# Causal mask of a self-attention moved from TensorE into VectorE's pass for maxima, with the steps of the loop turned

## What was changed

In the causal attention the two mask products of the scores go, and VectorE's two reductions become two passes `tensor_tensor_reduce`, each of which adds the mask, now 256 columns wide in the pack, and takes the minimum of the negated sum; what it writes as a full tile (`unread`) is read by nobody. The two mask products of the transposed scores become one product of 256 columns, whose right side is the identity read twice. For both attentions the steps are turned: `LAG` is 9 instead of 8, and `weighted`, the transposition of the maxima, the shift of the queries and the division stand one or two steps later in their engines' orders.

```diff
-LAG = 8
+LAG = 9
@@ TensorE
                         last = mm(out[:, u * T:u * T + keys], held[:, u * P:(u + 1) * P], keys_of[:, 0:keys],
-                                  start=True, stop=not a.causal)
-                        if a.causal:
-                            last = mm(out[:, u * T + keys - P:u * T + keys], identb[:, :], causalb[:, :], start=False, stop=True)
+                                  start=True, stop=True)
...
                         last = mm(out[:, at:at + T - later], keys_of[:, k * P:(k + 1) * P], queries[:, later:T],
-                                  start=True, stop=not a.causal)
-                        if a.causal:
-                            last = mm(out[:, at:at + P], causalb[:, :], identb[:, :], start=False, stop=True)
+                                  start=not (a.causal and k), stop=not a.causal)
+                    if a.causal:
+
+                        last = mm(out.rearrange("p (k t) -> p k t", k=2)[:, :, 0:P], causalb[:, :],
+                                  identb[:, :].unsqueeze(1).broadcast_to([P, 2, P]), start=False, stop=True)
...
-                        if j == 0 and 0 <= it - 3 < H:
+                        if j == 1 and 0 <= it - 3 < H:
                             weighted(it - 3)
-                        if j == 1 and it >= 7 and (it - 7) % G == 0:
+                        if j == 2 and it >= 7 and (it - 7) % G == 0:
                             result_turned((it - 7) // G)
...
-                        if j == 2 and 0 <= it - 1 < H:
+                        if j == 3 and 0 <= it - 1 < H:
                             maxima_turned(it - 1)
-                        if j == 2 and 0 <= it - 3 < H:
+                        if j == 3 and 0 <= it - 3 < H:
...
                             back_to_tokens(it - 3)
@@ ScalarE
-                        if j == 1 and 0 <= it - 3 < H:
+                        if j == 2 and 0 <= it - 3 < H:
                             empty_weighted(it - 3)
-                        if j == 1 and it >= 7 and (it - 7) % G == 0:
+                        if j == 2 and it >= 7 and (it - 7) % G == 0:
                             result_ready((it - 7) // G)
@@ VectorE
                     if a.causal:
-                        v.tensor_reduce(nm[:, group % 2, 0, j:j + 1], scores[:, 0:P], AX.X, ALU.max, negate=True)
-                        last = v.tensor_reduce(nm[:, group % 2, 1, j:j + 1], scores[:, T:2 * T], AX.X, ALU.max, negate=True)
+                        if n >= 4:
+                            a.wait(dve, "max_ready", n - 3)
+                        for u in range(2):
+                            keys = T if u else P
+                            last = v.tensor_tensor_reduce(unread[:, n % 4, u * P:u * P + keys], scores[:, u * T:u * T + keys],
+                                                          col("a", "causal")[:, T - keys:T], -1.0, -MASKED, ALU.add, ALU.min,
+                                                          nm[:, group % 2, u, j:j + 1])
...
-                for it in range(H + 3):
+                for it in range(H + 4):
                     for j in range(HG):
                         if it < H:
                             maxima(HG * it + j)
-                        if j == 2 and 0 <= it - 1 < H:
+                        if j == 3 and 0 <= it - 1 < H:
                             shifted_queries(it - 1)
-                        if j == 3 and 0 <= it - 3 < H:
-                            divided(it - 3)
+                        if j == 1 and 0 <= it - 4 < H:
+                            divided(it - 4)
```

More of the change, by code:

```diff
@@ L64 @@
 LAYOUT = {
-    "a": [("ident", P), ("headmask", H), ("slot", HG), ("shift", HG), ("causal", P), ("la0", D), ("lb0", 3 * D), ("w0", 3 * D),
+    "a": [("ident", P), ("headmask", H), ("slot", HG), ("shift", HG), ("causal", T), ("la0", D), ("lb0", 3 * D), ("w0", 3 * D),
           ("bq0", 1), ("bk0", 1), ("bv0", D)],
@@ L223, in decoder @@
         rec = area(2, 2 * HG)
+        unread = area(4, T + P)
         area = Area()
@@ L1470, in context_operands @@
             def context_operands():
-                activation(laterb[:, :], col("a", "causal"), ACT.Copy, scale=-1.0).then_inc(constants, 1)
+                activation(laterb[:, :], col("a", "causal")[:, P:T], ACT.Copy, scale=-1.0).then_inc(constants, 1)
                 act.wait_ge(sf["w1_split"], 1 + SORTED)
@@ L1511, in _ @@
             activation(identb[:, :], ident, ACT.Copy).then_inc(constants, 1)
-            activation(causalb[:, :], col("a", "causal"), ACT.Copy).then_inc(constants, 1)
+            activation(causalb[:, :], col("a", "causal")[:, P:T], ACT.Copy).then_inc(constants, 1)
             act.wait_ge(constants, CONSTANTS)
@@ L1912, in experts @@
                 v.tensor_copy(onesb[:, :], ones[:, 0:P])
-                v.tensor_scalar(before_of[:, :], col("a", "causal"), 0.0, None, ALU.is_lt)
+                v.tensor_scalar(before_of[:, :], col("a", "causal")[:, P:T], 0.0, None, ALU.is_lt)
                 v.memset(pickb[:, NT, :], 0.0)
@@ L2345, in _arrange @@
         "headmask": (np.arange(P)[:, None] // HD == np.arange(H)[None]).astype(np.float32),
-        "causal": np.where(np.arange(P)[None] <= np.arange(P)[:, None], 0.0, MASKED).astype(np.float32),
+        "causal": np.where(np.arange(T)[None] - P <= np.arange(P)[:, None], 0.0, MASKED).astype(np.float32),
         "la0": rows(f("L0_attn_la_attn")), "lb0": rows(f("L0_attn_lb_attn").T), "w0": f("L0_attn_w_attn").T,
```

## The computation

```python
def _L0_attn_ref(x, w_attn, b_attn, la_attn, lb_attn, w_proj, b_proj, la_proj, lb_proj):
    B, T, C, H = (2, 256, 128, 16)
    HD = C // H
    qkv = lora_linear(x, w_attn, b_attn, la_attn, lb_attn)
    q, k, v = jnp.split(qkv, 3, axis=2)
    q, k, v = (rs(q), rs(k), rs(v))
    att = jnp.einsum('bhqd,bhkd->bhqk', q, k) * (1.0 / np.sqrt(HD))
    causal = jnp.tril(jnp.ones((Tlen, Tlen), dtype=bool))
    att = jnp.where(causal[None, None], att, -jnp.inf)
    att = jax.nn.softmax(att, axis=-1)
    y = jnp.einsum('bhqk,bhkd->bhqd', att, v)
    return lora_linear(y, w_proj, b_proj, la_proj, lb_proj)
...
def _L0_ffn_ref(...):
    xn = _ln(x, ln1_g, ln1_b)
    scores = jnp.einsum('bqhd,bkhd->bhqk', q, k) / jnp.sqrt(jnp.float32(dh))
    attn = jax.nn.softmax(scores, axis=-1)
    ctx = jnp.einsum('bhqk,bkhd->bqhd', attn, v).reshape(b, s, d)
    x = x + ctx @ Wo + bo
    ...
...
x = x + _L0_attn_ref(_layernorm(x, axis=-1), ...)
x = x + _L0_xattn_ref(ctx_1024, _layernorm(x, axis=-1), ...)
x = x + _L0_ffn_ref(_layernorm(x, axis=-1), ...)
x = x + _L1_attn_ref(_layernorm(x, axis=-1), ...)
x = x + _L1_xattn_ref(_layernorm(x, axis=-1), ctx_1024, ctx_1024, mask_1xSxS2_ff0, ...)
x = x + _L1_ffn_ref(_layernorm(x, axis=-1), ...)
```

## Where the time went without the edit

| what | value |
|---|---|
| measured time, median of three | 941.05 us |
| profiled execution, its own time | 941.59 us |
| span of its profile | 939.7 us |
| busy over the span: TensorE (PE), VectorE (DVE), ScalarE (ACT), GpSimd (POOL) | 90%, 60%, 51%, 27% |
| TensorE busy, 60 to 70 us (causal attention) | 9.97 of 10 us, clock 1.00 |
| VectorE busy, 60 to 70 us; 30 to 100 us | 7.44 of 10 us; 50.0 of 70 us |
| TensorE and VectorE busy, 600 to 610 us (second attention) | 8.93 and 7.18 of 10 us |
| VectorE's reductions in the causal attention, lines 1608 and 1609 | 288 ns (128 columns), 415 ns (256 columns), 64 of each |
| transposed maxima of the second attention, line 648 | first at 571.3, last at 640.6 us |

### Profiler output for the unedited kernel

How to read it: one execution, slowest core, us unless ns; L and a number is a source line. 1 busy time by engine, 2 the same in 40 slices (tenths; PEclk the granted TensorE clock), 3 DMA queues, 4 the chain that set the end, 5 groups by cost and what they waited for, 6 DMA issues and landing times.

```text
span 939.7 us, 19518 instructions
## 1 busy us (share of the span) xinstructions
PE 847.7 (90%) x6498; PEld 695.7 (74%) x6498; DVE 561.1 (60%) x1561; ACT 480.4 (51%) x1154; POOL 256.1 (27%) x541
## 2 busy tenths in 40 slices
PE   5999879999999999999999968885897888887788
PEld 3888668888888888888888756663796566665565
DVE  3876466555655566655655347774544577666474
ACT  2455465555555555555555315664464476677141
POOL 3864120000000000000000047551075577776110
PEclk9999999999999999999999989999899899999995
DMA  7000000000000000000000030001222000000000
GB/s 270 2 2 1 1 1 1 1 1 1 0 0 0 0 0 0 0 0 0 0 0 0 1 115 1 2 1 28 88 47 59 1 1 0 0 0 0 24 1 22
DMA packets 9410, 15.85 MB, mean 17 GB/s; under 512 B 816, under 2 KB 5040, under 8 KB 8976
## 3 DMA queue, kind: packets, MB, share of 16 engines
q1 hardware_dynamic: 8400, 13.23, 4.2%
q0 software_dynamic: 960, 1.97, 0.9%
HBM read 13.16 MB, written 2.03 MB: 16 GB/s over the span
## 4 chain that ended last, share of the span: by engine, by line
PE 76%; ACT 7%; DVE 6%; issue 6%; POOL 3%; DMA 1%; ACTq 1%; DVEq 0%; POOLq 0%; SPq 0%
PE psum L875 9%; PE psum L887 9%; PE psum L855 5%; PE psum L856 5%; PE psum L857 5%; PE psum L847 5%; PE psum L598 4%; ACT arena L1301 4%; PE psum L840 3%; PE psum L617 3%; PE psum L635 3%; PE psum L956 2%; PE psum L566 1%; PE psum L1034 1%; PE psum L648 1%
## 5 line engine op out<-in xcount | busy, mean ns | idle before, releaser
L1818 DVE TENSOR_REDUCE xnegmax<-psum 128x1 f32<-128x768 f32 x128 | 122.4, 956 | 139.5 <-PE psum L857 139.3
L1405 ACT ACTIVATE arena<-psum,xnegmax 128x768 f32<-128x768 f32 x128 | 115.5, 903 | 139.5 <-DVE xnegmax L1818 97.8
L2265 POOL COPY acur<-A_all 128x128 f32 (+1 forms) x18 | 5.2, 293 | 388.1 <-PE psum L840 388.1
L875 PE MATMUL psum<-pack_a,arena 128*128 128x128 f32 x768 | 106.8, 275 | 0.2 <-ACT arena L1396 0.2
L1249 ACT ACTIVATE arena<-psum 128x384 f32<-128x384 f32 (+1 forms) x128 | 69.5, 546 | 71.2 <-PE psum L620 42.1
L855 PE MATMUL psum<-kv_high,xq_high 128*128 128x384 f32 x256 | 101.5, 396 | 1.8 <-DVE kv_low L1813 1.6
L875 PEld LDWEIGHTS psum<-pack_a,arena 128*128 128x128 f32 x768 | 87.5, 141 | 13.9 <-issue 12.3
L1396 ACT ACTIVATE arena<-psum 128x512 f32<-128x512 f32 x128 | 75.9, 593 | 42.5 <-PE psum L875 42.5
L887 PE MATMUL psum<-arena,xv 128*64 128x256 f32 x768 | 89.9, 383 | 0.0
L856 PE MATMUL psum<-kv_low,xq_high 128*128 128x384 f32 x256 | 86.8, 339 | 0.0
L857 PE MATMUL psum<-kv_high,xq_low 128*128 128x384 f32 x256 | 86.7, 339 | 0.0
(11 more groups left out here) (309 smaller groups left out, 1853.6 us busy)
## 6 DMA issues: line engine op xcount, KB each, us to landing
w1all<-in_w SPq DMA_DIRECT2D x1, 2048.0 KB, 8.2
arena<-in_w SPq DMA_DIRECT2D x1, 2048.0 KB, 10.8
pack_v<-in_pack_v SPq DMA_DIRECT2D x1, 1088.0 KB, 9.0
pack_l<-in_pack_l SPq DMA_DIRECT2D x1, 1079.5 KB, 12.0
pack_q<-in_pack_q SPq DMA_DIRECT2D x1, 1024.0 KB, 6.9
pack_a<-in_pack_a SPq DMA_DIRECT2D x1, 653.0 KB, 6.1
pack_f<-in_pack_f SPq DMA_DIRECT2D x1, 556.0 KB, 9.9
x<-in_x SPq DMA_DIRECT2D x2, 256.0 KB, 3.0
```

The costliest lines, as they stand in the source:

```text
L875: last = transpose(bank[4 + (3 * u + c) % 2][:, (2 * i + h) * P:(2 * i + h + 1) * P], xprob[:, u % 2, h * KEYS + kt * P:h * KEYS + (kt + 1 ...
L1405: activation(xprob[:, u % 2, half * KEYS:(half + 1) * KEYS].rearrange("p (c w) -> p c w", c=2), src, ACT.Exp, bias=xnegmax[:, u % 2, half: ...
L1818: v.tensor_reduce(xnegmax[:, u % 2, half:half + 1], banks_pair(half), AX.XY, ALU.max, negate=True)\
```

## A guess before measuring

VectorE was to become the causal attention's limit at 95% busy: 70 us become 62, so 9.5 us gone over sixteen groups, 8.5 us after losses at the ends; 932.5 us, range 925 to 941 us.

## Measured

The edit saved 0.55% of the run time.

The kernel after the change takes 935.96 us, the median of 20 runs, beside 941.18 us for the kernel before in as many: a ratio of 0.9945, 95% interval 0.9924 to 0.9967, or 5.2 us less. The profiled execution has a span of 935.9 us (before 939.7 us). One execution of a kernel further down, the one in which TensorE masks the scores again, took 1194.33 us at a granted clock of 0.648, and its median is that of the nine others.

What follows compares the result with a forecast made beforehand.

Steps and rivals of the forecast that it cites:

- TensorE sets the pace, and a mask product costs about 0.12 us, so 0.36 us a step go.: Causal attention: TensorE paces; three of four mask products, about 0.12 us each, go, about 0.36 us a step.
- VectorE's new pass costs 0.87 us a head instead of 0.70, 0.68 us a group more.: Causal attention, VectorE's maxima: adding the mask raises a head from 0.70 to 0.87 us, a group to 4.34 us.
- The limit passes to VectorE, which then runs at 95%.: Causal attention, 30 to 100 us: VectorE, with 59 us of work at 95%, becomes the limit; 70 us become 62.
- The turned steps keep VectorE from waiting.: Step order: TensorE gets one more step before the transposed maxima, so VectorE does not wait; no separate size.
- The second attention stays as it is.: Second slotted self-attention: no work changes, so groups keep following each other in 4.62 us.
- Nothing changes behind the causal attention.: Stretch from the causal attention to the cross attention: the prediction gave no term for it.
- its 9.5 us for the causal attention: Causal attention: gain over all sixteen groups, from 8 us over 70 us; 8.5 us after losses at either end.
- 1.45 us a group: Causal attention: TensorE's relief per group from the removed mask products, leaving it about 3.8 us a group.

## Review

### Why the prediction was right in direction, and where it was wrong

The main cause of the gain is the mask products that left TensorE in the causal attention. TensorE was busy 59.73 of 60 us there, so it set the pace. With the mask moved and every step left in its old order, the attention, from its first to its last transposition of maxima, fell from 78.7 to 67.2 us and the kernel to 931.49 us beside 943.29 us. Put back one at a time on that kernel, the scores' mask products brought 7.3 us back, and the second mask product of the transposed scores 3.5 us. The other half of the change, the turned steps, worked against it: 1.7 us more in the causal attention and 2.9 us more in the second.

- **TensorE sets the pace, and a mask product costs about 0.12 us, so 0.36 us a step go.** Right, nearly to the size. The step right behind the weighted sums took 0.90 us from its first product to that of the next step before (62.77 to 63.67 us) and 0.56 us with the mask moved and the old order (60.87 to 61.43 us): 0.34 us less. Four steps and 15 groups of that are 20.4 us, and 11.5 us came out. Part of the rest came up as waits: between 30 and 90 us TensorE stood still for 0.27 us before and for 4.78 us in that kernel, about 5 us over the whole attention. What took the others no row shows.
- **VectorE's new pass costs 0.87 us a head instead of 0.70, 0.68 us a group more.** Wrong, and this is the term on which the working rests. It adds up durations, 0.420 + 0.286 + 2 x 0.083 us, and they came as forecast; but the read of the accumulator starts together with the instruction that follows. From one start to the next a head took 0.55 to 0.56 us with the new pass and 0.53 us with plain reductions, about 0.1 us a group more. The trace before the change shows the same at the instruction from which the durations were taken: its reads start at 862.77 and 863.11 us, each together with the instruction that follows.
- **The limit passes to VectorE, which then runs at 95%.** Wrong. It ran at 48.66 of 60 us, 81%, and waited for TensorE's scores and transposed maxima in most of the rest. With its plain reductions put back the attention took 68.6 us instead of 68.9, but that takes only some 1 us of work from VectorE. TensorE stayed the busier engine, 54.59 of 60 us, now with waits for ScalarE in its own order: the sums wait for the last exponential of their group, and the next transposition of maxima waits until ScalarE has emptied the sums. The first is shown by the runs in the second attention. The second is read from the trace: in the causal attention the wait ahead of the transposition, loads and products together, went from 1.0 us in 2 waits to 8.0 us in 18, and where it ends, at 60.75 us, ScalarE has been done with the sums since 60.69 us. No run took it away, so it is not shown that it holds the loop. The Trainium skill (Perfetto Trace Analysis, "Optimizing Scalar/DVE Operations") speaks of ScalarE and VectorE causing bubbles on other engines without being saturated. The trace agrees: between 30 and 90 us ScalarE was busy 33.09 of 60 us, VectorE 48.66, and TensorE stood still for 5.41 us.
- **The turned steps keep VectorE from waiting.** Wrong. With the old steps and the new pass the attention was 1.7 us shorter, 67.2 us against 68.9. Nothing in VectorE's pass needed the later shift.
- **The second attention stays as it is.** Wrong, and this is the step with the clearest price. No work changed there, but it went from 69.3 to 72.2 us: the sums had come within one step of the exponential they need, and waited 4.1 us in 16 waits instead of 0.7 us in 2. With LAG 8 there, all else as in the change, it took 69.6 us and the wait was gone; with its whole old order, 69.3 us. The forecast went by the work, and did not count the distance from the last exponential to the sums, which LAG and the place of the sums set together.
- **Nothing changes behind the causal attention.** The forecast has no term for it. After the change the granted clock falls to 0.55 and 0.60 between 104 and 112 us, where it had been 1.00, and the way from the last transposition of maxima to the first product of the cross attention takes 22.9 us instead of 20.4. So 2.5 us of the 9.8 were given back at once.

The sum over the profiled pair: -9.8 us in the causal attention, +2.5 behind it, +2.9 in the second attention, +0.6 in all else, -3.8 us; the medians of 20 runs say -5.2 us. The forecast was 8.5 us less, 932.5 us, in a range of 925 to 941 us, and 935.96 us lies in it. That its 9.5 us for the causal attention come near the 9.8 us measured is luck: it let only part of TensorE's relief come out because it had VectorE too dear. With VectorE at its measured price the same working has no limit but TensorE, and lets out all of its 1.45 us a group, 21.8 us over 15 groups. Waits on TensorE, and losses outside that attention, made up for it.

### What to carry to other kernels

When an engine that is 99% busy is relieved, price not only the engine that takes the work over: look for the waits which the removed work had covered; here 11.5 of some 20 us came out. Price an instruction on VectorE, as on TensorE, from one start to the next and not by adding up durations; here that is 0.56 us a head, and the durations add up to 0.87. When the steps of a software pipeline are turned, list for every consumer how many steps, and what work, lie between it and its last producer, in each loop that shares the code; here one step too few cost 2.9 us in an attention whose work was untouched, and one number brought it back. Where a change has a work part and an order part, run each alone: the work part alone was better than both.

### What was not expected of the hardware

- The clock behind the causal attention went with the length of that attention. In the five kernels in which that attention took 67.2 to 68.9 us, the kernel after among them, rows between 100 and 112 us show a clock below 1.00 (down to 0.50 in the kernel with 67.2 us, 0.55 and 0.60 in the kernel after), and the way to the cross attention took 21.9 to 22.9 us. In the three with 70.7, 74.5 and 78.7 us it stayed at 1.00, and the way took 20.1 to 20.4 us. Ahead of the fall TensorE was busy 2.71 of 4 us in the kernel after. With the two mask products of the transposed scores put back it was busy 2.46 of 4 us between 104 and 108 us, and with TensorE masking the scores again 2.87 of 4 us, and the clock held; so such windows do not tell why, and that stays open. The levels fit the Trainium skill (TensorE: Matmul & The Clock Gate, "Part 1"): the array runs at 1.2 or 2.4 GHz, set by how busy it has been. A row between 0.50 and 1.00 would then be a mixture. The same 32 products took 3.24 us with the clock at 0.60 in the mean of the row, and 2.06 us at 1.00.
- One bfloat16 mask product of 256 columns in place of two of 128 saved 3.5 us of the attention over 15 groups of four heads, 0.06 us each, though it streams as many columns.
- On VectorE the read of an accumulator, 83 ns long, added next to nothing: it started together with the next instruction, and two passes with their reads took 0.56 us from start to start where two plain reductions took 0.53 us.
